# New keys in one matmul per head: stacked halves, three copies of the new probabilities, one mask

**Profile.** How to read it: one execution, slowest core, us unless ns; L and a number is a source line. 1 busy time by engine, 2 the same in 40 slices (tenths; PEclk the granted TensorE clock), 3 DMA queues, 4 the chain that set the end, 5 groups by cost and what they waited for, 6 DMA issues and landing times. The chain is left out here.

```text
span 2825.3 us, 72073 instructions
## 1 busy us (share of the span) xinstructions
PE 2461.1 (87%) x20588; PEld 1585.6 (56%) x20588; DVE 1937.1 (69%) x5450; ACT 1535.4 (54%) x4281; POOL 1351.6 (48%) x1607
## 2 busy tenths in 40 slices
PE   0778787879899899947999999999999999999987
PEld 0443434334444444425777777777766777777754
DVE  5756665678788788846766766676666766776734
ACT  4535454445455455526666666566655666666633
POOL 5110101046666566645655555555555555655523
PEclk8889999989999999978999999999999999999998
DMA  4545354543322322258766666676666666676715
GB/s 170 193 143 199 126 206 143 193 150 83 117 78 80 118 81 78 78 185 298 237 221 225 238 211 224 224 235 216 219 220 218 217 211 219 228 239 213 243 60 195
DMA packets 371038, 510.89 MB, mean 181 GB/s; under 512 B 38115, under 2 KB 284323, under 8 KB 370084
## 3 DMA queue, kind: packets, MB, share of 16 engines
q1 hardware_dynamic: 329828, 364.98, 39.2%
q0 software_dynamic: 38720, 138.96, 14.5%
q10 hardware_dynamic: 2304, 4.20, 0.4%
HBM read 406.28 MB, written 101.71 MB: 180 GB/s over the span
## 5 line engine op out<-in xcount | busy, mean ns | idle before, releaser
L1259 POOL TENSOR_TENSOR SS<-SS,st 128x544 f32<-128x544 f32 x512 | 559.8, 1093 | 592.6 <-DVE st L1361 586.1
L1296 ACT ACTIVATE PT<-bank 128x512 f16<-128x512 f32 x512 | 305.1, 596 | 473.0 <-PE bank L1464 472.4
L1366 DVE SCALAR_TENSOR_TENSOR PT<-bank,PT 128x512 f16<-128x512 f32 x512 | 353.7, 691 | 123.6 <-ACT PT L1296 121.4
L1288 ACT ACTIVATE SS<-SS,st 128x544 f32<-128x544 f32 x512 | 383.6, 749 | 16.7
L1355 DVE CUSTOM_DVE_ANT_0 SS<-bank,MK,mnew 128x512 f32<-128x512 f32 x512 | 375.0, 732 | 18.5 <-PE bank L107 18.2
L105 PE MATMUL bank<-PT,V 128*128 128x128 f16 x2048 | 374.9, 221 | 0.9 <-DVE PT L1366 0.7
L106 PE MATMUL bank<-PT,V 128*128 128x128 f16 x2048 | 374.8, 221 | 0.0
L107 PE MATMUL bank<-PT,V 128*128 128x128 f16 x2048 | 374.6, 221 | 0.0
L966 ACT ACTIVATE junk<-bank 128x128 f32<-128x128 f32 x640 | 177.4, 277 | 271.3 <-PE bank L107 168.4
L1464 PEld LDWEIGHTS bank<-identf,SS 128*128 128x128 f32 x2048 | 256.3, 142 | 112.3 <-POOL SS L1259 18.1
L1464 PE MATMUL bank<-identf,SS 128*128 128x128 f32 x2048 | 313.0, 276 | 4.0 <-POOL SS L1259 3.9
(11 more groups left out here) (272 smaller groups left out, 6000.8 us busy)
## 6 DMA issues: line engine op xcount, KB each, us to landing
KT<-kt_split SPq DMA_DIRECT2D x1024, 128.0 KB
bg_raw<-in_bulk SPq DMA_DIRECT2D x74, 512.0 KB, 3.8
qt_split<-QTA SPq DMA_DIRECT2D x256, 128.0 KB, 2.2
QT<-qt_split SPq DMA_DIRECT2D x64, 512.0 KB, 5.1
w_split<-bg_split SPq DMA_DIRECT2D x40, 512.0 KB, 2.9
W<-w_split SPq DMA_DIRECT2D x24, 512.0 KB, 7.6
kt_split<-bg_split SPq DMA_DIRECT2D x16, 512.0 KB, 3.1
v_split<-bg_split SPq DMA_DIRECT2D x16, 512.0 KB, 2.8
```

The costliest lines, as they stand in the source:

```text
L1259: pool.tensor_tensor(SS[:, x, :], SS[:, x, :], st[:, x, 2:3].to_broadcast([P, CL + S]), ALU.mult).then_inc(s["norm"], 1)
L1288: act.activation(SS[:, x, :], SS[:, x, :], ACT.Exp, bias=st[:, x, 3:4], accum_out=st[:, x, 1:2]).then_inc(s["exp"], 1)
L1296: act.activation(PT[:, t % 2, 0, :], PTB[t % 2][:, :], ACT.Copy, scale=PSC).then_inc(s["pt_hi"], 1)
L1366: dve.scalar_tensor_tensor(PT[:, t % 2, 1, :], PTB[t % 2][:, :], PSC, PT[:, t % 2, 0, :], ALU.mult, ALU.subtract).then_inc(s["pt_lo"], 1)
```

**Old kernel.**

| what | value |
|---|---|
| median of 3 runs | 2827.91 us (2825.42 to 2828.26) |
| profiled execution, own time | 2827.06 us |
| span of its trace | 2825.3 us |
| mean granted TensorE clock, share of full speed | 0.952 |
| busy TensorE matmul (PE) / weight load (PEld) | 2461.1 us (87%) / 1585.6 us (56%) |
| busy VectorE (DVE) / ScalarE (ACT) / GpSimd (POOL) | 1937.1 (69%) / 1535.4 (54%) / 1351.6 us (48%) |

**Reference program.**

```python
# 32 query heads, 8 key/value heads, head size 128; four query heads share a key/value head
q, k, v = rope(rmsnorm(x @ Wq.T)), rope(rmsnorm(x @ Wk.T)), x @ Wv.T      # 32 new tokens
keys   = concat(k_cache[pages][:512], k)      # 512 cached slots, those beyond the length masked
values = concat(v_cache[pages][:512], v)
out = softmax(q @ keys.T / sqrt(128)) @ values @ Wo.T
```

**Modification.** The new values of a sequence are loaded as 96 rows: the high half, the low half and the high half again (three transfers of 32 rows x 2 KB in place of four of 32 x 1 KB). GpSimd multiplies the 32 new probabilities in an instruction of its own and writes them three times side by side into a new tile NP3; the 512 cached ones follow in a second instruction. TensorE turns a 128-column window of NP3 per head (four transposes per four heads in place of two). ScalarE copies 512 columns as f16 in place of 256, and VectorE subtracts on rows 64 to 95 alone, over 512 columns in place of 256 on all rows. One matmul per head then replaces three. In the stage before, `late` stores the halves of the values in the order that this needs. The mask has one buffer and is written one step later.

```diff
@@ -854,7 +854,7 @@
         KN = sb("KNA", [P, 2, 2, 2 * P], F16)
-        VH = sb("VHA", [P, 2, 2, 2, HD], F16)
+        VH = sb("VHA", [P, 2, 2, 2 * HD], F16)
@@ -892,9 +892,8 @@
                     sp.wait_ge(s["vh_lo"], n + 1)
-                    r, q = 2 * (hp % 2), hp // 2
-                    rows = dram["vn"][ds(g * P, P), :].rearrange("t (r q c) -> t r q c", r=HK // 2, q=2)
-                    sp.dma_start(rows[:, r:r + 2, q, :], VH[:, i, :, :, :].rearrange("p v h d -> p v (h d)")).then_inc(v_out[i], 16)
+                    rows = dram["vn"][ds(g * P, P), :].rearrange("t (h c) -> t h c", h=2)
+                    sp.dma_start(rows[:, :, hp * 2 * HD:(hp + 1) * 2 * HD], VH[:, i, :, :]).then_inc(v_out[i], 16)
@@ -970,7 +969,7 @@
                         act.wait_ge(v_out[i], k * 16)
-                    act.activation(VH[:, i, :, 0, :], banks[i * 3][:, 2 * HD:].rearrange("p (v d) -> p v d", d=HD), ACT.Copy, scale=1.0 / WS).then_inc(s["vh_hi"], 1)
+                    act.activation(VH[:, i, 0, :], banks[i * 3][:, 2 * HD:], ACT.Copy, scale=1.0 / WS).then_inc(s["vh_hi"], 1)
@@ -1054,7 +1053,7 @@
                             dve.wait_ge(s["vh_hi"], n + 1)
-                            dve.scalar_tensor_tensor(VH[:, i, :, 1, :], banks[i * 3][:, 2 * HD:].rearrange("p (v d) -> p v d", d=HD), 1.0 / WS, VH[:, i, :, 0, :],
+                            dve.scalar_tensor_tensor(VH[:, i, 1, :], banks[i * 3][:, 2 * HD:], 1.0 / WS, VH[:, i, 0, :],
                                                      ALU.mult, ALU.subtract).then_inc(s["vh_lo"], 1)
@@ -1135,12 +1134,13 @@
         KN = sb("KN", [P, 2, J, P], F16)
-        VN = sb("VN", [P, QU, Q, 2, HD], F16)
+        VN = sb("VN", [P, J * HD], F16)
         SS = sb("SS", [P, 2 * QU, CL + S], F32)
         PT = sb("PT", [P, 2, 2, CL], F16)
-        PN = sb("PN", [P, 2, 2, QU // 2, P], F16)
-        MK = sb("MK", [P, 2, CL], BF16)
+        PN = sb("PN", [P, 2, QU * P], F16)
+        NP3 = sb("NP3", [P, 2 * (QU * 3 * S + S)], F32)
+        MK = sb("MK", [P, CL], BF16)
         iota = sb("iota2", [P, CL], F16)
@@ -1171,6 +1171,9 @@
+        def fresh(x):
+            return SS[:, x, CL:] if x % 2 == 0 else SS[:, x, 0:S]
+
         def known(m, low):
@@ -1196,16 +1199,15 @@
-                    rows = dram["vn"][ds(bb * S, S), :].rearrange("t (r c) -> t r c", r=QU)
-                    for r in range(QU):
-                        sp.dma_start(VN[S + S * (r % 2):2 * S + S * (r % 2), r, :, :, :].rearrange("p q h d -> p (q h d)"),
-                                     rows[:, r, :]).then_inc(s["vn_in"], 16)
+                    rows = dram["vn"][ds(bb * S, S), :].rearrange("t (h c) -> t h c", h=2)
+                    for i, h in enumerate((0, 1, 0)):
+                        sp.dma_start(VN[S * i:S * i + S, :], rows[:, h, :]).then_inc(s["vn_in"], 16)
                 load_keys(0, 0)
-                sp.wait_ge(s["pad"], 1)
+                sp.wait_ge(s["pad"], 2)
                 load_values(0)
@@ -1256,10 +1258,16 @@
                     pool.wait_ge(s["rec"], m + 1)
-                    pool.tensor_tensor(SS[:, x, :], SS[:, x, :], st[:, x, 2:3].to_broadcast([P, CL + S]), ALU.mult).then_inc(s["norm"], 1)
+                    if t % QU == 0 and not known(m, 2 * QU):
+                        pool.wait_ge(s["tn_mm"], n * (T // QU) + t // QU - 1)
+                    pool.tensor_tensor(NP3[:, x * 3 * S + x // QU * S:(x + 1) * 3 * S + x // QU * S].rearrange("p (k t) -> p k t", t=S), fresh(x).unsqueeze(1).to_broadcast([P, 3, S]),
+                                       st[:, x, 2:3].unsqueeze(1).to_broadcast([P, 3, S]), ALU.mult).then_inc(s["norm"], 1)
+                    pool.tensor_tensor(cached(x), cached(x), st[:, x, 2:3].to_broadcast([P, CL]), ALU.mult).then_inc(s["norm"], 1)
                 pool.memset(one[:, :], 1.0).then_inc(s["marked"], 1)
-                pool.memset(VN[:, :, :, :, :], 0.0).then_inc(s["pad"], 1)
+                pool.memset(VN[:, :], 0.0).then_inc(s["pad"], 1)
+                pool.memset(NP3[:, :], 0.0).then_inc(s["pad"], 1)
+                pool.wait_ge(s["pad"], 2)
                 pool.wait_ge(s["marked"], 1)
@@ -1299,7 +1307,7 @@
                         act.wait_ge(s["pn_mm"], k - 1)
-                    act.activation(PN[:, x, 0, :, :].rearrange("p k t -> p (k t)"), NEWB[:, 0:2 * P], ACT.Copy, scale=PSC).then_inc(s["tn_hi"], 1)
+                    act.activation(PN[:, x, :], NEWB[:, :], ACT.Copy, scale=PSC).then_inc(s["tn_hi"], 1)
@@ -1352,7 +1360,7 @@
                         recip(n, t - 2)
-                    dve.tensor_tensor_reduce(cached(x), SB[t % 2][:, :], MK[:, (t // J) % 2, :], 1.0, mnew[:, (t // QU) % 2, t % QU:t % QU + 1],
+                    dve.tensor_tensor_reduce(cached(x), SB[t % 2][:, :], MK[:, :], 1.0, mnew[:, (t // QU) % 2, t % QU:t % QU + 1],
                                              ALU.add, ALU.max, st[:, x, 0:1]).then_inc(s["ttr"], 1)
@@ -1370,15 +1378,14 @@
                         dve.wait_ge(s["tn_mm"], k - 1)
-                    fresh = pairs[:, QU // 2 * x:QU // 2 * (x + 1), CL:CL + 2 * S]
-                    dve.tensor_copy(fresh, NEWB[:, 0:QU * S].rearrange("p (k t) -> p k t", t=2 * S)).then_inc(s["sn_ev"], 1)
+                    pair = pairs[:, QU // 2 * x:QU // 2 * (x + 1), CL:CL + 2 * S]
+                    dve.tensor_copy(pair, NEWB[:, 0:QU * S].rearrange("p (k t) -> p k t", t=2 * S)).then_inc(s["sn_ev"], 1)
                     dve.wait_ge(s["sn_ev"], k + 1)
-                    dve.tensor_reduce(mnew[:, x, :].rearrange("p (k v) -> p k v", v=2), fresh.rearrange("p k (v t) -> p k v t", t=S), AX.X, ALU.max).then_inc(s["mnew_ok"], 1)
+                    dve.tensor_reduce(mnew[:, x, :].rearrange("p (k v) -> p k v", v=2), pair.rearrange("p k (v t) -> p k v t", t=S), AX.X, ALU.max).then_inc(s["mnew_ok"], 1)
                     dve.wait_ge(s["tn_hi"], k + 1)
-                    dve.scalar_tensor_tensor(PN[:, x, 1, :, :].rearrange("p k t -> p (k t)"), NEWB[:, 0:2 * P], PSC,
-                                             PN[:, x, 0, :, :].rearrange("p k t -> p (k t)"), ALU.mult, ALU.subtract).then_inc(s["tn_lo"], 1)
+                    dve.scalar_tensor_tensor(PN[2 * S:3 * S, x, :], NEWB[2 * S:3 * S, :], PSC, PN[2 * S:3 * S, x, :], ALU.mult, ALU.subtract).then_inc(s["tn_lo"], 1)
@@ -1394,23 +1401,23 @@
-                    if not known(bb, 2):
-                        dve.wait_ge(s["ttr"], bb * J - J)
-                    dve.tensor_scalar(MK[:, b % 2, :], iota[:, :], lcol[:, b:b + 1], -BIG, ALU.is_ge, ALU.mult).then_inc(s["mask_ok"], 1)
+                    if not known(bb, 1):
+                        dve.wait_ge(s["ttr"], bb * J)
+                    dve.tensor_scalar(MK[:, :], iota[:, :], lcol[:, b:b + 1], -BIG, ALU.is_ge, ALU.mult).then_inc(s["mask_ok"], 1)
                         new_scores(n * (T // QU) + t // QU + 1, (t // QU + 1) % 2)
-                    if j == 3 and not (last and b == BT - 1):
-                        if b == BT - 1:
-                            lengths(n + 1)
-                        mask(n * BT + b + 1, (b + 1) % BT)
                     if not (last and t >= T - 3):
                     probs_lo(n, t)
+                    if j == 4 and not (last and b == BT - 1):
+                        if b == BT - 1:
+                            lengths(n + 1)
+                        mask(n * BT + b + 1, (b + 1) % BT)
                     if j % QU == QU - 1:
@@ -1457,7 +1464,7 @@
                     m, x = n * T + t, t % (2 * QU)
-                    pe.wait_ge(s["norm"], m + 1)
+                    pe.wait_ge(s["norm"], 2 * m + 2)
                     if not known(m, 2):
@@ -1466,8 +1473,9 @@
                     pe.wait_ge(s["mnew_ok"], NQ if isinstance(k, int) and k == NQ - 1 else k + 2)
-                    for i in range(QU // 2):
-                        last = pe.transpose(NEWB[:, i * P:(i + 1) * P], pairs[:, QU // 2 * x + i, CL - S:CL + 3 * S], res["identf"][:, :])
+                    for i in range(QU):
+                        c = (QU * x + i) * 3 * S + x * S
+                        last = pe.transpose(NEWB[:, i * P:(i + 1) * P], NP3[:, c:c + P], res["identf"][:, :])
                     last.then_inc(s["tn_mm"], 1)
@@ -1487,11 +1495,11 @@
                     if q == 0:
-                        pe.wait_ge(s["vn_in"], bb * (16 * QU) + 16 * QU)
+                        pe.wait_ge(s["vn_in"], bb * 48 + 48)
                     pe.wait_ge(s["tn_lo"], k + 1)
                     for i in range(QU):
-                        last = mm3(pe, OB[q][:, i * P:(i + 1) * P], lambda h: VN[:, i, q, h, :],
-                                   lambda h: PN[:, q, h, i // 2, :], False, i == QU - 1)
+                        last = pe.matmul(OB[q][:, i * P:(i + 1) * P], VN[:, (QU * q + i) * HD:(QU * q + i + 1) * HD],
+                                         PN[:, q, i * P:(i + 1) * P], start=False, stop=i == QU - 1, skip_group_check=True)
                     last.then_inc(s["pn_mm"], 1)
```

(1 more changed line is left out.)

**Forecast.** The prediction took TensorE to bound attention (busy 381.25 of 400 us). From 2827.9 us it took 27.8 us off for TensorE's net saving and added 5 for waits on GpSimd: about 2805 us, range 2790 to 2825.

**After the run.** About level: a run takes 0.20% less time than it did.

| | before | after |
|---|---|---|
| median of 19 runs each | 2828.26 us (2819.33 to 2832.89) | 2821.40 us (2814.80 to 2831.93) |
| ratio after to before | | 0.9980, 95% interval 0.9971 to 0.9989 |
| profiled execution / span | 2827.06 / 2825.3 us | 2818.39 / 2816.6 us |
| busy PE / DVE / ACT / POOL | 2461.1 / 1937.1 / 1535.4 / 1351.6 us | 2438.8 / 1979.6 / 1576.6 / 1480.8 us |

A forecast was written before the change was run, and what follows sets the result against it.

The forecast's parts named there:

- Eight of twelve matmuls fall away: TensorE, each group of four heads: eight of twelve new-key matmuls fall away, 0.447 us less per group.
- Two more transposes: TensorE's turn of the new probabilities, each group of four heads: two more f32 transposes, 0.23 us more.
- GpSimd's second instruction: GpSimd's multiply before TensorE's turn: 0.30 us more a step, mostly slack; one group per tile, perhaps two, gives back 5 to 8 us.
- The loop's edge and the clock behind it: Branch back between looped attention tiles and TensorE's clock after it: the prediction gave them no term.
- ScalarE's wider copy and VectorE's wider subtraction: Split of the new probabilities: both come ahead of a product one step later, with room; no cost in the sum.
- The later mask and the new order of the stored values: Mask written later, and the values' halves stored in a new order: claimed to cost nothing that the author could see.

**Why the prediction was right in its direction and wrong in its size.**

It said 2805 us, 23 us less; measured were 2821.4 us, 5.7 us less by the ratio. That the time lies inside the range of 2790 to 2825 us is owed to the range's width, and "faster by over 0.2%" came out on its border (0.20%, 0.11 to 0.29).

Attention runs 16 tiles of 32 steps: the first and the last as straight code, 14 in a loop whose branch back is called the edge here. The main cause of the small gain: TensorE's net saving, 25.5 us in steps 4 to 28 of the looped tiles, is for the larger part paid back around the loop's edges. In the looped tiles 14.5 us came back: TensorE waited 2.9 us for GpSimd before its turns where it waited 0.0, it idled 5.5 us more at the edges and within scores for nothing that the profile shows, and it ran 54.6 in place of 41.0 us at its lower clock, which costs about 6 us (an estimate from steps at either clock). The first tile gave back 4 us and the last 3.

- *Eight of twelve matmuls fall away, 57 us in 128 groups.* Right: with one product alone in the kernel before, it took 52.6 us less (47.8 to 57.7).
- *Two more transposes, 29 us.* Right: added alone they took 33 us (28 to 38), 25 us in attention of the trace.
- *GpSimd's second instruction costs 0.3 us a step, mostly in slack, and gives back 5 to 8 us, in one group per tile or two.* The duration was right (349 ns). As the price of the whole this step failed: added alone to the kernel before, the instruction took 17 us (13 to 21). TensorE's wait before its turns explains about half of that (4.0 us of idle time before, 12.9 with the instruction); the rest came as idle time at the edges (+2.4 us), as time at the lower clock (51.2 in place of 41.0 us in the looped tiles) and outside attention (some 2 us). The wait itself was foreseen well: with the whole change it grew from 4.0 to 11.1 us, and without the copies the changed kernel was 6 us faster. The first tile, where no step has an output projection, was not counted: it grew by 2.8 us when the instruction was added and shrank by 2.8 us when it was taken out. One or two groups in 16 tiles are 4.8 to 9.6 us, not 5 to 8, and the sum used the low end. I had also read slack from a wait of 3.3 us; a wait that is just zero looks the same as one with room.
- *The loop's edge and the clock behind it* were no term of the sum, put at nothing without a reason. This is the step that failed most: 5.5 us more idle time and about 6 us for the clock in the looped tiles of the changed kernel. Before the change the first four steps of a tile took 10.3 us at a granted clock of 1.00 and 11.6 to 12.6 us where it fell. It is a likely reason why undoing parts helps so little: without GpSimd's copies the idle time before the turn went from 11.1 back to 3.8 us, but the time at the lower level rose from 281 to 292 us of the whole run, the edges by another 2 us, and the kernel gained only 6 us (2814.5 us).
- *ScalarE's wider copy and VectorE's wider subtraction have room.* Not borne out, nor refuted: with the split as narrow as before, the changed kernel took 2815.9 us in place of 2821.4, at the edge of what the intervals resolve. Its first tile fell by 2.0 us, but its time at the lower clock fell too, from 281 to 274 us.
- *The later mask and the new order of the stored values cost nothing.* The mask is right within 0.2% (ratio 1.0010, 0.9999 to 1.0021). The order was not tried alone; attention's first score starts at 1269.5 us before and 1271.6 us after, and at up to 1274.5 us in kernels with the old order, so the traces show no cost clear of that spread.

The Trainium skill, "TensorE: Matmul & The Clock Gate", section "Wait — 56ns, not 53.3ns?", gives 55.6 ns from start to start for 128 columns at 2.4 GHz and 106.7 ns at 1.2 GHz; the traces agree (56 ns, and about 107 ns in the first step of a tile whose clock fell).

Open: why the edges and the time at the lower clock grew. It is shown where the time went, not what in the change sent it there. With neither the copies nor the wide split, 10 us were gained on the kernel before (ratio 0.9964), where the ratios of one product alone (0.9814) and two transposes alone (1.0117) make about 20; its trace has 6.5 us more at the edges and 5.7 us more in steps 0 to 3. No run held the clock or the edge fixed.

**What to carry to other kernels.**

A saving on the busiest engine counts in full only in the steps where that engine never waits. Cut a loop's period by its steps: here the first steps of 32, right behind the branch and with little or no output projection between a score and the turn after it, turned a 0.35 us longer chain on an idle-looking engine into 0.39 us in every looped tile. Give the branch and the clock behind it a term of their own in the sum. And a term measured by adding it to the old kernel need not come back when it is taken out of the new one (17 and 6 us here).

**What the runs showed of the hardware.**

- TensorE idles 3.0 to 5.4 us at each of the 13 edges before the change and 3.4 to 4.7 us after it, waiting for nothing that the profile shows (47.9 and 51.1 us in all); over the kernels tried here the sum moved between 46.8 us (two transposes more) and 54.3 us (no copies, narrow split), one trace each. The Trainium skill, "Runtime: NRT & Kernel Launch", section "Instruction fetch mechanics", says that a taken branch to code outside the fetched pages stalls until the target page is there. No run here shows that this is the cause. An idle time of 0.5 to 1.3 us in the middle of a score, which has no other releaser, would fit it: in the three kernels that have it (the changed one, with the narrow split, and with neither copies nor wide split) it always begins 2.66 us into a tile, and only in tiles whose first steps kept the full clock (two of 0.2 us, later in a tile, aside).
- That idle time at the edge is often followed by the lower clock: in the first four steps of 11 of 13 tiles before the change, and of 11 of 13 after. The first looped tile, which no edge precedes, kept the full clock there in all ten traces.
- On GpSimd two multiplies of 96 and 512 columns took 349 + 1039 ns where one of 544 took 1093: of the added 0.30 us some 0.19 us are fixed cost (a one-column instruction takes 193 ns), the rest the two more copies.
